# A fused layer tower on one core: the graph layer's linear part written out batch by batch, its attention terms as columns of the product, search rounds placed closer, and two first norms in one

**Profile.** One profiled execution on the slowest core, in us unless ns is written; L12 is line 12 of the kernel. 1 busy time (PEld: TensorE's weight loads), 2 busy tenths in 40 slices (PEclk: granted clock), 3 DMA queues, 4 the chain that ended last, 5 costly groups with the idle time before them and its releaser, 6 DMA issues.

```text
span 5032.5 us, 72002 instructions
## 1 busy us (share of the span) xinstructions
PE 2456.5 (49%) x28112; PEld 1808.4 (36%) x28112; DVE 2371.6 (47%) x5135; ACT 1182.8 (24%) x2684; POOL 2763.9 (55%) x2870
## 2 busy tenths in 40 slices
PE   4666764764884688858788400024242433421000
PEld 3556654223664577743367400012121222211000
DVE  8867666677774344454677300024233232421344
ACT  2232332322442334434444200001011110110000
POOL 0000000004563677777777777777777777776773
PEclk8778886886986899978899655555555555555555
DMA  2033431750001911115311200112121222211113
GB/s 77 6 43 39 60 39 28 123 88 24 19 23 29 31 27 29 27 27 102 72 16 22 39 23 2 37 39 67 41 68 45 62 58 50 59 36 45 43 43 88
DMA packets 345079, 226.07 MB, mean 45 GB/s; under 512 B 214943, under 2 KB 302848, under 8 KB 342336
## 3 DMA queue, kind: packets, MB, share of 16 engines
q1 hardware_dynamic: 247472, 164.51, 16.4%
q0 software_dynamic: 92464, 49.28, 6.6%
q10 hardware_dynamic: 4896, 8.92, 0.8%
HBM read 136.08 MB, written 86.40 MB: 44 GB/s over the span
## 4 chain that ended last, share of the span: by engine, by line
POOL 52%; issue 19%; DVE 16%; PE 8%; DMA 3%; ACT 1%; SPq 0%; POOLq 0%; DVEq 0%; ACTq 0%
POOL arena L480 20%; POOL arena L463 19%; PE bank L494 8%; POOL arena L490 5%; POOL edge_dst_terms L472 5%; POOL arena L450 2%; DVE arena L1075 2%; DVE arena L1074 2%; DMA arena<-sort_exchange 1%; DVE arena L1080 1%; DVE arena L1079 1%; DMA sort_exchange<-arena 0%; DVE arena L1209 0%; DVE arena L1181 0%; DVE ln_stat L1183 0%
## 5 line engine op out<-in xcount | busy, mean ns | idle before, releaser
L494 PE MATMUL bank<-arena 64*64 64x64 f32 (+11 forms) x25478 | 2150.2, 292 | 1732.1 <-ACT arena L973 1181.2
L494 PEld LDWEIGHTS bank<-arena 64*64 64x64 f32 (+5 forms) x25478 | 1525.9, 165 | 2340.6 <-ACT arena L973 1254.4
L480 POOL DMA_INDIRECT arena<-node_table,arena x1088 | 1031.0, 948 | 331.6 <-issue 331.6
L463 POOL DMA_INDIRECT arena<-node_table,arena x960 | 945.3, 985 | 292.9 <-issue 292.2
L450 POOL DMA_INDIRECT arena<-sorted_keys,key_block_idx x256 | 253.3, 989 | 513.9 <-DVE key_block_idx L1214 390.0
L443 POOL IOTA arena<- 128x1024 int32 x1 | 1.0, 990 | 784.3 <-DVE h_res L1159 784.3
L494 PE MATMUL bank<-ident,arena 128*128 128x128 f32 (+2 forms) x2048 | 294.2, 316 | 246.6 <-ACT arena L953 89.6
L494 PEld LDWEIGHTS bank<-ident,arena 128*128 128x128 f32 (+2 forms) x2048 | 263.2, 189 | 280.9 <-DVE arena L1360 104.8
L975 ACT ACTIVATE bank<-bank 128x512 f32<-128x512 f32 x32 | 18.6, 582 | 1378.5 <-DVE bank L1422 1378.5
L1414 DVE COPY arena<-arena 128x4 f32<-128x4 f32 x32 | 5.8, 182 | 644.7 <-DMA arena<-node_table,arena 644.2
L490 POOL DMA_INDIRECT arena<-sums_sorted,arena x256 | 261.5, 1022 | 79.1 <-issue 77.7
(11 more groups left out here) (378 smaller groups left out, 2853.5 us busy)
## 6 DMA issues: line engine op xcount, KB each, us to landing
arena<-expert_gates SPq DMA_DIRECT2D x64, 512.0 KB, 9.2
arena<-node_table,arena POOLq DMA_INDIRECT x2048
sums_sorted<-arena SPq DMA_DIRECT2D x32, 768.0 KB, 3.3
expert_out<-arena SPq DMA_DIRECT2D x64, 256.0 KB, 2.5
arena<-expert_out SPq DMA_DIRECT2D x16, 1024.0 KB, 5.6
sort_exchange<-arena SPq DMA_DIRECT2D x14, 1024.0 KB, 3.9
early_rows<-arena POOLq DMA_DIRECT2D x15, 768.0 KB
arena<-early_rows SPq DMA_DIRECT2D x15, 768.0 KB, 4.2
```

The source lines that it names most:

```text
L463: G.indirect_dma_start(out=early_b[j%2][:,c,:],out_offset=None,in_=tbl, in_offset=bass.IndirectOffsetOnAxis(ap=gidx[:,j*CW+c:j*CW+c+1],axi ...
L480: G.indirect_dma_start(out=rch[:,j%NB,c,:],out_offset=None,in_=tbl, in_offset=bass.IndirectOffsetOnAxis(ap=gidx[:,CA+j*CW+c:CA+j*CW+c+1],a ...
L494: mm=lambda o,a,b,st=True,sp_=True: nc.tensor.matmul(o,a,b,start=st,stop=sp_,skip_group_check=True)
```

**Old kernel.**

- median of 3 runs: 5032.54 us (5029.94 to 5033.18)
- the profiled execution: 5034.23 us
- its span, first to last instruction: 5032.5 us
- busy: POOL, PE, DVE, ACT: 2763.9, 2456.5, 2371.6, 1182.8 us
- granted TensorE clock, mean: 0.689 of full

**Reference program.**

```python
h = tok(x)                                   # embedding, small MLP, layernorm
h = h + attn0(layernorm(h))                  # gated linear recurrence (RWKV kind) over time
h = h + ffn0(layernorm(h))                   # starts with a layernorm of its own; 8 experts, 2 chosen
h = h + attn1(layernorm(h))                  # windows of 64 rows, 8 heads
h = h + ffn1(layernorm(h), edge_index)       # graph attention as a gate, 4 experts
```

```python
hg = (x_flat @ W_gat).reshape(M, 4, 4)       # 64 -> 16
a_src = (hg * att_src).sum(-1)               # 4 values per node
a_dst = (hg * att_dst).sum(-1)               # 4 values per node
e = leaky_relu(a_src[src] + a_dst[dst], 0.2) # softmax over the edges of each dst
```

**Patch.** Five edits:

1. **One first norm instead of two** (both parts). The second norm is dropped. ACT's log gets scale (1+eps)/64 and bias eps squared in place of 1/64 and eps: rsqrt of v(1+eps)+eps^2 is what two norms in a row come to. `eps` has a second column for it. All sort steps that stood between or behind the norms stand behind the one.
2. **Product columns.** W_gat is loaded into both halves of a tile of 128 x 24 (two DMAs), and four small DVE operations (two multiplies, two reduces), before the attention of part 0, write W_gat times att_src and att_dst, summed, into columns 16 to 23.
3. **The graph stage written out**, 16 batches of four tiles per part. PE transposes tiles in pairs (two transposes of 128x128 a batch), starting when the norm's half is ready; ACT copies 128x256 into gxT, one place per batch; PE makes four products of 24 columns, contracting over one half of the rows each; DVE copies two pieces of 128x48 into nodeG. PE issues batch b's transposes ahead of batch b-1's products. SP stores the 16 table pieces first and then x in 32 pieces (16 before).
4. **Search rounds** ahead of attention groups 2, 4, 6, 8, 10, 12 and 14: seven, and one left.
5. **The last round behind the norm** of h that follows the attention.

The core of the diff (left out: the second half of semaphore bookkeeping, and counts of waits that follow from it):

```diff
@@ sync
-                with sp.Fori(k0,k1) as i:
-                    for l in range(2):
-                        need(sp,GL[l],G_STEPS,i,"act:xTs")
-                        sp.dma_start(x4[:,bass.ds(i*2+l,1),:],GL[l].xT[0:D].unsqueeze(1)).then_inc(s_xst[l],16)
-                        need(sp,GL[l],G_STEPS,i,"dve:rd")
-                        sp.dma_start(t4[:,bass.ds((i*2+l)*4,4),:],nodeG[:,bass.ds((i*2+l)*4,4),:]).then_inc(s_tst[l],16)
+                for b in range(t0//4,t1//4):
+                    sp.wait_ge(s_grow,b+1)
+                    sp.dma_start(t4[:,4*b:4*b+4,:],nodeG[:,4*b:4*b+4,:]).then_inc(s_tst[b%2],16)
+                sp.wait_ge(s_gcopy,t1//4)
+                for b in range(t0//4,t1//4):
+                    for h,s in HALVES:
+                        sp.dma_start(x4[:,b,:].rearrange("d (u a p) -> d u a p",u=2,a=2)[:,:,h,:],gxT[s,b-t0//4,:].rearrange("d (u p) -> d u p",u=2)).then_inc(s_xst[b%2],16)
@@ tensor
+                for b in range(g0,g1+1):
+                    if b<g1:
+                        pe.wait_ge(s_ghalf,2*part+[c for c,(a,z) in enumerate(NORMS[part]) if a<=4*b<z][0]+1)
+                        if b>=g0+4: pe.wait_ge(s_gcopy,b-3)
+                        for u in range(2): r=nc.tensor.transpose(PS[b%4][:,u*P:(u+1)*P],xn[:,4*b+2*u:4*b+2*u+2,:].rearrange("p a d -> p (a d)"),ident[:,:])
+                        r.then_inc(s_gturn,1)
+                    if b>g0:
+                        c=b-1
+                        pe.wait_ge(s_gcopy,c+1)
+                        if c>=g0+2: pe.wait_ge(s_grow,c-1)
+                        for t in range(4):
+                            s=HALVES[t%2][1]
+                            r=mm(PS[4+2*(c%2)+t%2][:,(t//2)*ROW:(t//2+1)*ROW],gxT[s,c-g0,(t//2)*P:(t//2+1)*P],gw[s,:])
+                        r.then_inc(s_gprod,1)
@@ scalar
-                norm_act(part); norm_act(part)
+                norm_act(part,twice=True)
...
                 norm_act(part)
+                for b in range(t0//4,t1//4):
+                    act.wait_ge(s_gturn,b+1)
+                    A.copy(gxT[:,b-t0//4,:],PS[b%4][:,0:2*P]).then_inc(s_gcopy,1)
+                for l in range(2): act.wait_ge(s_xst[l],32*k1)
@@ vector
-                norm(part,H,xn)
-                if part==0: steps_of(PRE_AT[0])
-                norm(part,xn,xn,s_xn)
-                if part==0: steps_of(PRE_AT[1])
+                norm(part,H,xn,s_xn,nx)
+                if part==0:
+                    for n_m in PRE_AT: steps_of(n_m)
...
+                    for k in range(2):
+                        lk(V.tensor_tensor(AL[0].K[:,0,0:16],gw[:,0:16],gatt[:,k,:],ALU.mult))
+                        lk(V.tensor_reduce(gw[:,16+4*k:20+4*k],AL[0].K[:,0,0:16].rearrange("p (g e) -> p g e",g=4),AX.X,ALU.add))
...
-                    if part==0 and i in (4,6,9,11,13,15): search_round()
+                    if part==0 and i in (2,4,6,8,10,12,14): search_round()
...
+                norm(part,H,xn,s_ghalf,ng)
                 if part==0:
                     while used[0]<8: search_round()
-                norm(part,H,xn)
...
+                for b in range(t0//4,t1//4):
+                    dve.wait_ge(s_gprod,b+1)
+                    for a in range(2): last=V.tensor_copy(nodeG[:,4*b:4*b+4,:].rearrange("p (u a) f -> p u a f",a=2)[:,:,a,:],PS[4+2*(b%2)+a][:,0:2*ROW].rearrange("p (u f) -> p u f",u=2))
+                    last.then_inc(s_grow,1)
+                dve.wait_ge(s_grow,t1//4)
+                for l in range(2): dve.wait_ge(s_xst[l],32*k1)
@@ gpsimd
-                ended(pool,GL,G_STEPS,t1//8)
+                pool.wait_ge(s_grow,t1//4)
```

80 lines of the change are left out of this document (17 added, 63 removed).

**Predicted.** Bound: a chain of waits, VectorE's path up to the first early gather, then GpSimd almost without a break. Terms -23.8 + 1.0 + 4 - 24.5 - 33.4 - 4.6 = -81.3 gave 4951 us, range 4938 to 4974.

**Outcome.** Change in run time: -1.5%.

| | before | after |
|---|---|---|
| median of the runs, us | 5032.86 (4 runs, 5029.94 to 5034.19) | 4958.35 (4 runs, 4950.53 to 4962.43) |
| ratio, 95% interval | | 0.9854 [0.9838, 0.9869] |
| span of the profiled execution | 5032.5 | 4952.9 |

A forecast was written before the change was run, and what follows sets the result against it.

The forecast's parts named there:

- second norm gone: Start of part 0: one of two first norms goes and all behind it moves up whole, -23.8 us.
- weights, memset: Ahead of the attention: four small dependent VectorE instructions for the product columns, +0.9 us, with the memset +1.0.
- attention, seven rounds: Attention of part 0: 15 steps with seven search rounds take 304.4 us against 301.2, taken as +4 us.
- last round behind the norm: End of part 0's attention: VectorE's 19.4 us wait for round 7's rows goes, 55.2 to 30.7 us, -24.5.
- graph stage: From norm and last round to first early gather: 57.8 to 24.4 us, at 1.5 us a batch, -33.4.
- GpSimd beside the norm: Part 1: gathers no longer slowed beside the second norm on VectorE, -4.6 us, bounds 0 and -10.
- Rival B: Feed-forward's start hangs on weights, gate loads or sort exchange, so the norm's 23.8 us would not come: 4975 us, 5%.
- The 6.4 us of a round: Attention of part 0: a step with a search round costs 6.4 us more, not the round's own 5.1.
- the bound of 0.8 us a batch: Graph stage: lower bound of a batch with all at full clock, giving -10 us against the 1.5 taken.
- Rival C: Graph stage: hand-overs, not matmuls, set the period, which stays at 3.4 us a batch: +26.6, 4978 us, 8%.
- A: Attention of part 0: TensorE's clock stays at its lower level in every group, up to 5174 us, 3%.
- D: Gathers of part 0 find something late, so the earlier start gains nothing at the end: about 5030 us, 3%.

The follow-up runs named there:

- one norm alone: The kernel before with only the one norm in place of two, without its second column of eps: 5006.20 us, ratio 0.9957.
- rounds at the old steps: The changed kernel with search rounds at the old six attention steps and the two left over behind the norm: 4948.03 us, ratio 0.9834.
- both edits undone: The changed kernel with search rounds at the old six steps and the last two ahead of the norm again: 4970.60 us, ratio 0.9879.
- spread rounds: The changed kernel with block-matrix graph weights and all search rounds cut into 8-tile instructions, spread over attention and graph copies: 4918.82 us, ratio 0.9775.
- last round in pieces: The changed kernel with block-matrix graph weights and the last search round cut into 8-tile instructions behind the graph stage's first copies: 4944.34 us, ratio 0.9823.

**Why the prediction held, and where its terms were off.**

| term | forecast | trace of after | by the experiments |
|---|---|---|---|
| second norm gone | -23.8 | -23.9 | -22.8 alone |
| weights, memset | +1.0 | +0.8 | |
| attention, seven rounds | +4 | +3.4 (15 steps, 304.6) | +7 |
| last round behind the norm | -24.5 | -24.4 (55.2 to 30.8) | -19.4 or -24.5 of wait, -5.1 of a round |
| graph stage | -33.4 | -33.2 (57.8 to 24.6) | -30.6 alone |
| GpSimd beside the norm | -4.6 | -5.3 | -4.5 alone |
| sum | -81.3 | -82.6; elsewhere +2.4, +0.9, -0.3: -79.6 | |

*One norm.* Right. The sort steps begin at 820.30, 23.8 us behind the norm's start, and what waits behind moves up whole. Rival B is out.

*Attention.* The term of the sum that was mis-sized. The forecast took the 301.2 us of before as its base, with 56.3 us for three steps without a round. Those were slow in that trace alone (their 32 products with the identity took 5.3 to 5.5 us and not 3.83): in the three other kernels with six rounds (one norm alone, rounds at the old steps, both edits undone) the same three take 17.2 us each, and the 15 steps 297.2, 297.3 and 293.7 us. With seven rounds the changed kernel (three traces) and the four others have 303.3 to 304.6. So the 304.4 us worked out for after are met, but the base lies 4 us lower in other executions, and the edit costs 7 us. That the +4 was met by +3.4 is luck of that one execution. The forecast of the time did not suffer, since the same slow steps stood in the 301.2 and in the 5034.23 from which the sum was taken. No wait hid them. GpSimd's fifth round of gathers starts when VectorE has done round 2, so the rows of round 7 move with the attention: VectorE waits 19.41 us for them with the slow steps (before) and 19.42 without (one norm alone). The timeline of GpSimd there, before and with one norm:

```profile
1395.77 0.94 POOL L450 DMA_INDIRECT arena<-sorted_keys,key_block_idx  x1 [18.28 <-DVE arena L1228]
```

```profile
1368.17 0.94 POOL L450 DMA_INDIRECT arena<-sorted_keys,key_block_idx  x1 [18.12 <-DVE arena L1228]
```

The 6.4 us of a round were right at 6.0 to 7.2. A round costs more in the attention than its 5.1 us of VectorE, though VectorE waits in each step, 2.64 and 1.89 us at the longest: placed whole it fills only the one wait before the next step (1.9 us), and the stretch behind it has the lower clock, as the earlier trace rows showed. That its size and place cause this is shown by the spread rounds. How much of it is order and how much clock can be read from the ninth step of both round edits undone, which has a whole round and a clock of 1.00 throughout, and takes 20.32 us (window, clock third from last):

```profile
1360.00:1380.00 20.00, 14.44 (x192) 11.61 (x191) 17.38 (x36) 8.66 (x28) 10.53 (x12) 1.00 0.06 17
```

So the order costs 3.1 us over the 17.2 of a step without a round, and the lower clock the other 2.8 to 4.1 that the rest of the steps with a round have. Cut and spread, the order costs nothing (the first five steps, 17.2 to 17.3), and the 16 us are the clock's: ten steps with 1.4 to 1.7 us more. The rule of the Trainium skill, TensorE: Matmul & The Clock Gate, section "HAM oscillation — how this bites in real kernels", that the forecast cited pushes the same way, and 0.81 beside 1.00 above agrees.

*Round 7 and the norm.* Right in sum: 30.8 us with no wait. But the forecast named the closer rounds as what brings the rows in time, and did not ask what the norm alone would cover. The runs show that either would have done, the move behind the norm with 0.6 us to spare and with round 6 beside it, and that the seventh round in the attention is a loss of some 2 us.

*Graph stage.* 24.6 us from the norm and round to the first gather, 24.4 forecast. Its main term was a little low: 1.60 us a batch, forecast 1.5. From start to start the eight records of a batch's products took 0.99, not 0.94, its transposes 0.62 and not 0.55; over 14 batches that is 1.4 us more. Most of it comes back at the two ends, at batches with no transposes just ahead of their products: the first of the 14 has its copies 1.0 us after those of the first two batches, the last 0.85 us after the one before. That the clock starts low and stays there was right, 0.50 over the whole stage, and with it the choice of 1.5 over the bound of 0.8 us a batch. From the last copy to the first gather (1570.6 to 1573.5) 2.9 us as before. Rival C is out at 1.60 against 3.4, and the period is indeed TensorE's: half the products took 0.42 off it, while VectorE waits 1.28 us of each 1.60.

*GpSimd.* Right, and so is going by the row: the gathers are held up. The Trainium skill, SBUF — State Buffer, section "Who interferes with whom", infers that building descriptors isn't held up by tensor_tensor, by which the term would be 0; but it also lets an operation with two SBUF inputs contend with a GpSimd instruction that reads SBUF. A gather reads its row numbers from SBUF (the second input, arena), so the trace agrees with the second rule, and whether the building of descriptors is held up too no run here shows. Timelines of VectorE and POOL of after, beside the norm of part 1:

```profile
2164.07 2.29 DVE L1166 SCALAR_TENSOR_TENSOR arena<-ln_stat,h_res 128x2048 f32<-128x2048 f32 x1
...
2171.34 2.29 DVE L1170 TENSOR_TENSOR arena<-arena,ln_stat 128x2048 f32<-128x2048 f32 x1 [0.65 <-ACT ln_stat L908]
```

```profile
2164.22 2.96 POOL L461 DMA_INDIRECT arena<-node_table,arena  x1 [0.30 <-issue]
...
2171.84 2.60 POOL L461 DMA_INDIRECT arena<-node_table,arena  x1 [0.30 <-issue]
...
2174.75 0.94 POOL L461 DMA_INDIRECT arena<-node_table,arena  x1 [0.30 <-issue]
```

*Rivals A and D.* Steps without a round take 17.2 us in all three traces of the changed kernel, and the first gather's 75 us arrive at the end with 5 more from GpSimd. Both are out.

**What to carry to other kernels.**

Two edits that remove the same wait are worth it once: undo each alone before keeping both, as one may cost (here some 2 us by the table, within the spread of the medians). Work of a second engine that must stand in a loop bound by several engines goes into the waits that are there, cut to their length: pieces of 1.3 to 1.4 us in waits of 1.9 and 2.6 us cost 16 us, all of them by the clock, where the same work whole cost 39. And where one trace is the base of a difference, look whether its steps are typical, or take the base from equal steps elsewhere in it.

**What was not expected of the hardware.**

A gather that GpSimd issues while VectorE runs an operation with two large SBUF inputs ends only 0.8 us after that operation does (404 of the 507 gathers issued beside such operations of 128x2048 in the twelve traces; 91 that start in the first 0.03 us of the operation get through at 0.94, and 12 search gathers, one a trace, end 1.4 us behind it): with the operation of 2164.07, over at 2166.36, the gather ends at 2167.18; with that of 2171.34, over at 2173.63, at 2174.44. Gathers beside nothing take 0.94 us. The eight slow ones beside the two norms of before follow the same rule: that of 2255.50 ends at 2257.44, 0.8 us behind the operation that runs from 2254.34 to 2256.63. So the price is up to the operation's own length, once for each such operation, 4 to 6 us for a norm with four, by where the gathers fall (4.0 in one norm alone, 5.7 in after; the stretch of early gathers as a whole got 4.5 shorter when one norm went). None of the norm's four reduces, which have one input, held a gather: the last row above, beside a reduce, has 0.94 us. Nor did the TENSOR_TENSOR of 128x1024 with one input from SBUF and one from a PSUM bank (372 gathers, 0.94 to 0.95 us). But the number of inputs is not the whole rule: a TENSOR_SCALAR of 128x2048, with one input, holds a gather in the same way (16 of 16, ending 0.8 us behind it). VectorE and POOL, last round in pieces:

```profile
2452.63 1.22 DVE L1233 TENSOR_SCALAR arena<-arena 128x2048 f32<-128x2048 f32 x1
```

```profile
2453.10 1.57 POOL L461 DMA_INDIRECT arena<-node_table,arena  x1 [0.30 <-issue]
```

Executions of one program differ by up to 21.5 us on one chip (before, 5023.51 to 5045.01). In the twelve traces of this study, which share the recurrence before the norm, that norm starts between 788.6 and 807.9, and the granted clock takes another course each time (0.75 and 0.83 over the same 150 us). Why it does is open.
